# T5 attention of a small ViT on eight cores: softmax split between engines, scores ahead of the values

### What is the reference?

```
for i in range(4):
    nx = t5_layer_norm(h, ln1[i])
    q, k, v = (nx @ attn_q[i]), (nx @ attn_k[i]), (nx @ attn_v[i])   # 12 heads of 64
    scores = einsum('bqhd,bkhd->bhqk', q, k) + bias
    attn = softmax(scores, axis=-1)
    h = h + einsum('bhqk,bkhd->bqhd', attn, v) @ attn_o[i]
    nx = t5_layer_norm(h, ln2[i])
    y = relu(nx @ ffn_wi[i]) @ ffn_wo[i]     # + the experts in layers 1 and 3
    h = h + y
```

### Which lines change?

Units of image 0: POOL adds the negated maximum to the tile by head, ScalarE does one Exp over the whole 65x390, and VectorE sums it by head before the reciprocal. Units of image 1 keep one Exp per head with accumulated sums. TensorE makes only one of image 0's value matmuls ahead of the scores; the other parts of the values come behind them. One of the four value tiles is evicted by VectorE and three by ScalarE, behind the Exps. The PSUM banks of transposes, contexts, output and up projections are exchanged. In the residual, chunk 1 of `uT` is added before `ug` is formed.

```diff
@@ POOL
+                def by_head(u, x, op):
+                    h, i = UNITS[u]
+                    p = P[:, h, i, :].rearrange("p (h k) -> p h k", h=HB)
+                    return pool.tensor_tensor(p, p, x[:, i, h * HB:(h + 1) * HB].unsqueeze(2).broadcast_to([N, HB, N]), op)
+                def subtracted(u):
+                    wait(pool, p_max, layer, u + 1)
+                    by_head(u, mx, ALU.add).then_inc(p_sub.sem, 1)
+                def normalised(u):
                     wait(pool, p_inv, layer, u + 1)
...
+                    by_head(u, sm, ALU.mult).then_inc(p_nrm.sem, 1)
+                subtracted(0)
+                subtracted(2)
+                for u in range(4):
+                    normalised(u)
@@ ScalarE
             def exp(layer, u):
                 h, i = UNITS[u]
+                if i == 0:
+                    wait(act, p_sub, layer, h + 1)
+                    act.activation(P[:, h, i, :], P[:, h, i, :], ACT.Exp).then_inc(p_exp.sem, 1)
+                    return
...
-                wait(act, n_rc, layer, 1)
-                for h in range(2):
-                    wait(act, v_full, layer, h + 1)
-                    act.activation(v[0:N, 0, ...], bank[0:N, 4 + 2 * h, 0:HB * DK], ACT.Copy,
-                                   scale=rcol[:, 0:1]).then_inc(v_act.sem, 1)
                 for u in range(4):
                     exp(layer, u)
...
+                wait(act, n_rc, layer, 1)
+                values(0, 1)
+                values(1, 0)
                 wait(act, pt_full, layer, 3)
-                act.activation(PT[0:N, 1, 0, :], bank[0:N, TBANK[2], 0:HB * N], ACT.Copy).then_inc(pt_act.sem, 1)
+                act.activation(PT[0:N, 1, 0, :], bank[0:N, 2, 0:HB * N], ACT.Copy).then_inc(pt_act.sem, 1)
+                values(1, 1)
@@ VectorE, residual
-                if which == 0 or layer + 1 < LAYERS:
+                def add():
+                    dve.tensor_tensor(uT[:, c, :], uT[:, c, :], src, ALU.add).then_inc(n_u.sem, 1)
+                more = which == 0 or layer + 1 < LAYERS
+                if more:
                     wait(dve, n_next, layer, n)
+                if c:
+                    add()
+                if more:
...
                     dve.scalar_tensor_tensor(ug[:, c, :], src, gain, ug_next[:, c, :], ALU.mult, ALU.add).then_inc(n_ug.sem, 1)
-                dve.tensor_tensor(uT[:, c, :], uT[:, c, :], src, ALU.add).then_inc(n_u.sem, 1)
+                if not c:
+                    add()
@@ VectorE, softmax
             def inverse(layer, u):
...
+                if i == 0:
+                    step(dve.reduce_sum(s, P[:, h, i, :].rearrange("p (h k) -> p h k", h=HB), AX.X))
                 dve.reciprocal(s, s).then_inc(p_inv.sem, 1)
...
-                biased(layer, 0)
-                largest(layer, 0)
-                biased(layer, 1)
-                largest(layer, 1)
-                biased(layer, 2)
+                for u in range(3):
+                    biased(layer, u)
+                    largest(layer, u)
                 inverse(layer, 0)
-                largest(layer, 2)
                 biased(layer, 3)
+                largest(layer, 3)
                 inverse(layer, 1)
-                largest(layer, 3)
+                wait(dve, v_full, layer, 1)
+                dve.tensor_scalar(v[0:N, 0, 0:HB * DK], bank[0:N, VBANK[0][0], 0:HB * DK], rcol[:, 0:1], None,
+                                  ALU.mult).then_inc(v_dve.sem, 1)
+                inverse(layer, 2)
                 transposed(0)
-                values(0)
-                inverse(layer, 2)
                 transposed(1)
-                values(1)
                 inverse(layer, 3)
@@ TensorE
-                values0(0)
-                values1(0)
+                values0(0, 0)
                 for u, (h, i) in enumerate(UNITS):
                     wait(pe, k_ev, layer, h + 1)
                     wait(pe, q_ev, layer, min(u + 1, 2))
...
                     last.then_inc(s_full.sem, 1)
+                values0(1, 0)
...
-                values0(1)
+                values0(0, 1)
+                values0(1, 1)
+                values1(0)
                 values1(1)
                 transposed(layer, 0)
```

More of the change, by code:

```diff
@@ L315, in vit_tower @@
         k_full, k_ev = count("k_full", 2), count("k_ev", 2)
-        v_full, v_dve, v_act = count("v_full", 4), count("v_dve", 2), count("v_act", 2)
+        v_full, v_dve, v_act = count("v_full", 4), count("v_dve"), count("v_act", 3)
         s_full = count("s_full", 4)
         p_add = count("p_add", 4)
-        p_max = count("p_max", 4)
+        p_max, p_sub = count("p_max", 4), count("p_sub", 2)
         p_exp = count("p_exp", 4)
@@ L368, in vit_tower @@
         UNITS = [(h, i) for h in range(2) for i in range(IMAGES)]
-        TBANK, CBANK = (4, 6, 0, 1), (2, 3, 0, 1)
+        VBANK = ((4, 5), (6, 7))
         PT_DONE = ((pt_dve, 1), (pt_dve, 2), (pt_act, 1), (pt_dve, 3))
+        V_DONE = ((v_dve, 1), (v_act, 1), (v_act, 2), (v_act, 3))
         BU = HB * IMAGES
@@ L546, in _ @@
                     wait(pool, n_u, layer - 1, 4)
+                    wait(pool, n_ug, layer, 2)
                 else:
@@ L549, in _ @@
                 times_gain("t5_ln2", layer)
-                for u, (h, i) in enumerate(UNITS):
-                    wait(pool, p_inv, layer, u + 1)
-                    p = P[:, h, i, :].rearrange("p (h k) -> p h k", h=HB)
-                    x = sm[:, i, h * HB:(h + 1) * HB].unsqueeze(2).broadcast_to([N, HB, N])
-                    pool.tensor_tensor(p, p, x, ALU.mult).then_inc(p_nrm.sem, 1)
+                def by_head(u, x, op):
[6 more added lines that the diff above has]
+                def normalised(u):
+                    wait(pool, p_inv, layer, u + 1)
+                    by_head(u, sm, ALU.mult).then_inc(p_nrm.sem, 1)
[3 more added lines that the diff above has]
+                    normalised(u)
                 if layer + 1 < LAYERS:
                     wait(pool, n_u, layer, 2)
+                    wait(pool, n_ug, layer, 4)
                     times_gain("t5_ln1", layer + 1)
@@ L701, in _, with values @@
                     act.activation(qT[:, h * FH:(h + 1) * FH, :], chunks(bank[:, h], FH), ACT.Copy).then_inc(q_ev.sem, 1)
-                wait(act, n_rc, layer, 1)
-                for h in range(2):
-                    wait(act, v_full, layer, h + 1)
-                    act.activation(v[0:N, 0, h * HB * DK:(h + 1) * HB * DK], bank[0:N, 4 + 2 * h, 0:HB * DK], ACT.Copy,
-                                   scale=rcol[:, 0:1]).then_inc(v_act.sem, 1)
                 for u in range(4):
                     exp(layer, u)
+                def values(h, i):
+                    wait(act, v_full, layer, 2 * i + h + 1)
+                    act.activation(v[0:N, i, h * HB * DK:(h + 1) * HB * DK], bank[0:N, VBANK[h][i], 0:HB * DK], ACT.Copy,
+                                   scale=rcol[:, i:i + 1]).then_inc(v_act.sem, 1)
+                wait(act, n_rc, layer, 1)
+                values(0, 1)
+                values(1, 0)
                 wait(act, pt_full, layer, 3)
-                act.activation(PT[0:N, 1, 0, :], bank[0:N, TBANK[2], 0:HB * N], ACT.Copy).then_inc(pt_act.sem, 1)
+                act.activation(PT[0:N, 1, 0, :], bank[0:N, 2, 0:HB * N], ACT.Copy).then_inc(pt_act.sem, 1)
+                values(1, 1)
                 def contexts(u):
@@ L715, in contexts @@
                     act.activation(cT[0:DK, h * FH:(h + 1) * FH, i * N:(i + 1) * N],
-                                   bank[0:DK, CBANK[u], 0:FH * 2 * N].rearrange("p (j n) -> p j n", j=FH)[:, :, 0:N],
+                                   bank[0:DK, 4 + u, 0:FH * 2 * N].rearrange("p (j n) -> p j n", j=FH)[:, :, 0:N],
                                    ACT.Copy).then_inc(c_act.sem, 1)
@@ L723, in _ @@
                     wait(act, f_up, layer, 1)
-                    act.activation(hid[:, 0, 0:FH, :], chunks(bank[:, 0], FH), ACT.Relu).then_inc(f_ev0.sem, 1)
+                    act.activation(hid[:, 0, 0:FH, :], chunks(bank[:, 4], FH), ACT.Relu).then_inc(f_ev0.sem, 1)
                     t5_root(layer, 1)
@@ L747, in _ @@
                             act.activation(hid[:, slot(e), s * FH:(s + 1) * FH, :],
-                                           chunks(bank[:, (4, 0)[e % 2] + s], FH), ACT.Gelu).then_inc(e_act.sem, 1)
+                                           chunks(bank[:, (0, 4)[e % 2] + s], FH), ACT.Gelu).then_inc(e_act.sem, 1)
                         if e != 1 and e < 4:
@@ L992, in transposed @@
                     wait(dve, pt_full, layer, u + 1)
[L993 to L998, removed]
+                    dve.tensor_copy(PT[0:N, h, i, :], bank[0:N, u, 0:HB * N]).then_inc(pt_dve.sem, 1)
                 def contexts(u):
@@ L1003, in contexts @@
                     dve.tensor_copy(cT[DK:128, h * FH:(h + 1) * FH, i * N:(i + 1) * N],
```

(60 more changed lines are left out.)

### What did one profiled run look like?

How to read it: one execution, slowest core, us unless ns; L and a number is a source line. 1 busy time by engine, 2 the same in 40 slices (tenths; PEclk the granted TensorE clock), 3 DMA queues, 4 the chain that set the end, 5 groups by cost and what they waited for, 6 DMA issues and landing times.

```text
span 309.1 us, 7046 instructions; the slowest of 8 cores (305.5 to 309.1 us)
## 1 busy us (share of the span) xinstructions
PE 285.2 (92%) x2458; PEld 245.3 (79%) x2458; DVE 116.9 (38%) x320; ACT 127.5 (41%) x454; POOL 66.1 (21%) x83
## 2 busy tenths in 40 slices
PE   7999995999698999999699979899999889999996
PEld 7888964987498999987399749799999746778674
DVE  3345275334735212213733464423211365442421
ACT  2233248123933232403932385243221448862550
POOL 7101114020311232210211112005215015520020
PEclk9999998699879999999959995999999999999999
DMA  6999999096407199894506550417500000000000
GB/s 165 277 271 273 271 348 319 36 262 199 155 0 229 41 242 261 192 319 151 185 2 205 179 194 36 110 52 209 197 2 0 2 1 2 0 3 0 2 1 15
DMA packets 26034, 41.77 MB, mean 135 GB/s; under 512 B 11848, under 2 KB 18184, under 8 KB 26000
## 3 DMA queue, kind: packets, MB, share of 16 engines
q1 hardware_dynamic: 25856, 41.13, 45.0%
q10 hardware_dynamic: 144, 0.20, 0.2%
HBM read 41.22 MB, written 0.10 MB: 134 GB/s over the span
## 4 chain that ended last, share of the span: by engine, by line
PE 79%; ACT 8%; DVE 4%; issue 3%; DMA 2%; POOL 1%; SPq 0%; DVEq 0%; ACTq 0%; POOLq 0%
PE bank L1189 75%; ACT big L691 6%; PE bank L1395 2%; DMA ring<-in_weights 2%; PE bank L1627 1%; POOL big L555 1%; DVE big L938 1%; DVE mx L945 1%; ACT big L774 1%; DVE mx L1113 0%; DVE kz L1101 0%; ACT sq L673 0%; DVE ug L932 0%; DVE xn L859 0%; DVE sm L952 0%
## 5 line engine op out<-in xcount | busy, mean ns | idle before, releaser
L1189 PE MATMUL bank<-big,ring 128*128 128x130 f32 (+1 forms) x640 | 69.0, 283 | 0.2
L1189 PEld LDWEIGHTS bank<-big,ring 128*128 128x128 f32 (+1 forms) x640 | 61.9, 173 | 5.9 <-issue 4.0
L1189 PE MATMUL bank<-xn,ring 128*128 128x130 f32 (+1 forms) x384 | 35.2, 278 | 0.0
L1189 PEld LDWEIGHTS bank<-xn,ring 128*128 128x128 f32 (+1 forms) x384 | 33.4, 189 | 1.0
L691 ACT ACTIVATE big<-big,mx 65x65 f32<-65x65 f32 x96 | 32.2, 337 | 4.6 <-DVE mx L945 4.6
L1189 PE MATMUL bank<-big,v 128*128 128x130 f32 (+1 forms) x168 | 32.5, 343 | 0.1
L566 POOL TENSOR_TENSOR big<-big 128x390 f32<-128x390 f32 x16 | 17.6, 1117 | 61.2 <-ACT big L747 31.5
L1189 PE MATMUL bank<-ug,ring 128*128 128x130 f32 (+1 forms) x288 | 28.7, 282 | 0.5 <-DVE ug L932 0.5
L747 ACT ACTIVATE big<-bank 128x390 f32<-128x390 f32 x32 | 13.8, 504 | 36.2 <-PE bank L1189 36.2
L1189 PEld LDWEIGHTS bank<-big,v 128*128 128x128 f32 (+1 forms) x168 | 27.3, 227 | 1.2 <-issue 0.4
L1067 DVE TENSOR_TENSOR big<-big 128x390 f32<-128x390 f32 x16 | 12.1, 768 | 42.3 <-ACT big L747 35.4
(11 more groups left out here) (192 smaller groups left out, 384.0 us busy)
## 6 DMA issues: line engine op xcount, KB each, us to landing
ring<-in_weights SPq DMA_DIRECT2D x55, 576.0 KB, 6.5
ring<-in_weights SPq DMA_DIRECT2D x16, 384.0 KB, 6.3
ring<-in_weights SPq DMA_DIRECT2D x1, 480.0 KB, 6.8
ring<-in_weights SPq DMA_DIRECT2D x1, 292.0 KB, 2.8
big<-in_patches ACTq DMA_DIRECT2D x1, 192.0 KB, 3.6
big<-in_patches SPq DMA_DIRECT2D x1, 192.0 KB, 3.4
ring<-in_weights SPq DMA_DIRECT2D x4, 48.0 KB, 5.4
ring<-in_weights SPq DMA_DIRECT2D x3, 64.0 KB, 5.6
```

The source lines that it names most:

```text
L1189: return pe.matmul(dst, lhs, rhs, start=start, stop=stop)
```

### How long did it take before?

| what | us |
|---|---|
| median of 3 runs | 311.48 (311.08 to 312.04) |
| profiled execution | 310.63 |
| its span on the slowest core | 309.1 |
| TensorE matmul busy | 285.2 (92%) |
| ScalarE busy | 127.5 (41%) |
| VectorE busy | 116.9 (38%) |
| POOL busy | 66.1 (21%) |

### What was expected?

In the four T5 attention blocks TensorE was taken to wait for ScalarE's softmax, then run at a lower clock. 4 x 1.1 + 0.6 = 5 us of work plus 4 x 1.6 of clock was put at 11.5 us: 300 us, between 294 and 307.

### What happened to the run time?

Run time went down by 4.1%.

The changed kernel is faster: the ratio to the kernel before is 0.9588, with a 95% interval of 0.9558 to 0.9617, about 12.8 us of 311.8. The plain median of its four runs is 301.35 us, because in two of them (303.3 and 304.0 us) one or two cores took 300.6 to 302.4 us at a lower granted clock; the ratio is made without these two.

What follows compares the result with a forecast made beforehand.

Steps and rivals of the forecast that it cites:

- The wait term: T5 attention, four layers: third unit's transposes start 1.1 us earlier in each, 4 x 1.1 us of certain work.
- back to back: Layer 2 before the change: TensorE read as continuous from the third unit's transposes, after its normalisation at 153.95 us.
- that lead (2.2 us): T5 attention: the last normalisation can start 2.2 us earlier, with the TensorE gap shrinking from about 5 us to 2.
- The clock term: T5 attention: lower clock mostly avoided, 4 x 1.6 us, about half of the 3.4 us lost in each layer.
- The mechanisms: T5 softmax: whole Exp 0.49 us, POOL subtraction 0.83, VectorE sum 0.55; values behind scores start the softmax 1.3 us earlier.
- The sums at the layer ends: Residual at three layer ends: reordered sums give perhaps 0.3 us, entered in the total as 0.6 us.
- The way to the other side: T5 softmax: hops and VectorE queue delay second and fourth units over 1 us a layer, clock falls: 314 us; slower 0.06.

### Why the sum of the prediction was right and its two terms were not

The main cause: at full clock the change shortens the wait for the softmax by 10.2 us, in two nearly equal and additive parts, and the clock gives 2.5 more. With TensorE's waits filled by idle matmuls, so that its clock stayed at 1.00, the kernel before took 302.2 us on a core and the changed one 292.0. Without the fill they took 308.6 and 295.95, so the stretches at 1.2 instead of 2.4 GHz (called falls here) cost 6.4 us before and 3.9 after. The sum is 10.2 + 2.5 = 12.7 us. The prediction said 11.5: 5 of waits (4 layers at 1.1, and 0.6 at the layer ends) and 6.4 of clock. One term was 5.2 us too small and the other 3.9 too large, so that the sum came out is in part luck. (As written its terms give 11.4, and three layer ends at 0.3 would be 0.9 and not 0.6.) The two filled kernels ran on different chips, on which the kernel before differs by 0.4 us, so 10.2 and 6.4 are known to about that.

- **The wait term, 4 x 1.1 us, was too small by half.** The filled kernels show 18.95 us from the first eviction of the keys to the first residual of the attention before and 16.58 after, 2.4 us a layer. The failed step is the reading that from the transposes of the third of the four softmax units TensorE "is back to back", so that only the lead of that unit counts. It was back to back because it ran at half pace. At full clock the kernel before waits for POOL ahead of the transposes of the fourth unit as well (0.72 us, with the fill), and then the lead of the fourth unit counts. With the waits filled, the fourth transposes moved from 14.58 us after the keys to between 11.9 and 12.3; the prediction had that lead (2.2 us) and did not use it.
- **The clock term, 4 x 1.6 us, was too large, by the price of a fall.** The prediction took 3.4 us a layer as lost (a granted clock of 0.79 over 16 us) and half of that as avoided. Much more than half was avoided: all 32 stages (4 layers on 8 cores) had a fall before and 15 after, and a core's time at 1.2 GHz in them went from 23.9 to 6.4 us. But filling the waits of the kernel before gave back only 6.4 us on a core, 1.6 a layer, and of these 6.4 the change got 2.5. Much of the slow work filled time in which TensorE would have waited for the softmax anyway: in four of the 32 stages before, the fall ended ahead of the fourth transposes, and they took 18.95 to 18.97 us, as without a fall. The changed kernel has less wait to hide a fall in: its 15 stages with one took 17.8 to 18.4 us, the others 16.4 to 16.9. The Trainium skill ("TensorE: Matmul & The Clock Gate", section "HAM oscillation — how this bites in real kernels") counts the extra wall time of a throttled stretch as its length x (1 - 1.2/2.4). An estimate by that rule for the slowest core before is 309.1 x (1 - 0.956) = 13.6 us; this core's number gained 7.4 (309.1 to 301.7) with the clock at 1.00, so here the rule is an upper bound.
- **The mechanisms were named rightly, and their prices held.** The whole Exp took 0.53 us (0.49 forecast), the subtraction 0.84 (0.83), the sum 0.54 (0.55). The bias step on the scores came 1.36 us earlier (1.3). With TensorE's waits filled, the new order of the values alone gained 5.6 us on a core, the new softmax alone 4.6.
- **The falls go where TensorE has work in the wait.** Idle matmuls in the waits of the kernel before, and nothing else, took the falls from 32 stages to none. With the changed kernel's old order of the values put back, 30 of 32 stages had one; with its old softmax put back, 19; in the changed kernel, 15.
- **The sums at the layer ends** gave about what was said, 0.5 us against 0.6: from the start of the last scaled sum to the next moments took 1.58 us before and 1.32 after, at two of the three layer ends; behind the experts of layer 1 there was no difference.
- **The way to the other side** (more hops and a longer VectorE queue delay the second and fourth units, 314 us) did not come. VectorE's share of the chain rose from 4% to 10%, as its longer queue suggested, but the fourth unit's normalisation ends 11.5 to 11.8 us after the keys, where it ended after 14.4 to 14.5.

### What carries over to other kernels?

Where the clock is low, a continuous TensorE row does not mean that TensorE is the limit: lay the stage out again with the durations of full clock, and see which waits come back. To split a gain between waits and clock, fill the waits of both kernels with idle matmuls that end inside them, and compare the cores at full clock. Price a fall by that comparison: low clock times length counts slow work too that only fills a wait. Work that does not feed the next step (here three quarters of a value product) is worth most behind the step that another engine waits for, since it starts that engine earlier and keeps TensorE busy meanwhile.

### What did the runs show of the hardware?

- The same kernel has falls (stretches at 1.2 GHz) on some cores and not on others, in the same stage: in the attention of layer 0 of the changed kernel no core fell, in layers 1 to 3 fifteen of 24 stages did. In layer 2 of its slowest core TensorE was busy for 0.94 of the 2 us up to 145, and the clock was 0.50 from 147 to 149.
- A fall of the same length cost nothing in one place and 1.5 us in another. On core 2 of the kernel before the clock was 0.50 from 49.8 to 53.2 us, ahead of the fourth transposes, and that layer's attention took 18.96 us from the keys to the residual, as at full clock; in the changed kernel on core 5 it was 0.50 from 145.6 to 149.0, and the attention took 18.35 us, where that layer took 16.7 to 16.9 on the cores without a fall.
- With the changed kernel's waits filled, the clock of one core went to 0.50 at 272 us, in the last part of the program, where the records show TensorE busy for 4.00 of 4 us in the two windows ahead; a neighbour with nearly the same record stayed at 1.00. It cost 7.6 us of span (299.1 against 291.5). Why that core fell stays open; it was not tried.
